# Splitting the experts' second product into two halves of its input rows, with the sums in two banks

**Profile.** How to read it: one execution, slowest core, us unless ns; L and a number is a source line. 1 busy time by engine, 2 the same in 40 slices (tenths; PEclk the granted TensorE clock), 3 DMA queues, 4 the chain that set the end, 5 groups by cost and what they waited for, 6 DMA issues and landing times.

```text
span 513.7 us, 8038 instructions
## 1 busy us (share of the span) xinstructions
PE 481.9 (94%) x2896; PEld 230.2 (45%) x2896; DVE 267.9 (52%) x527; ACT 241.6 (47%) x423; POOL 166.9 (32%) x179
## 2 busy tenths in 40 slices
PE   7898777999999998999989999999999999999995
PEld 6565445445554544543333434433443443434432
DVE  2988977143333483635846445454444455444443
ACT  2577645554554544344364444444444444344342
POOL 1000222143333235574416225315315505514500
PEclk9899788999999999999999999999999999999999
DMA  7700000000000008451450642561561463354200
GB/s 148 125 0 1 1 0 2 0 1 2 0 1 1 0 6 170 80 120 41 85 115 15 133 100 38 117 120 38 108 122 49 87 120 66 69 119 91 45 0 16
DMA packets 36421, 30.21 MB, mean 59 GB/s; under 512 B 17950, under 2 KB 36382, under 8 KB 36382
## 3 DMA queue, kind: packets, MB, share of 16 engines
q1 hardware_dynamic: 35802, 29.63, 29.1%
q10 hardware_dynamic: 580, 0.07, 0.1%
HBM read 27.79 MB, written 1.90 MB: 58 GB/s over the span
## 4 chain that ended last, share of the span: by engine, by line
PE 81%; DVE 9%; ACT 3%; issue 2%; DMA 2%; POOL 2%; SPq 1%; POOLq 0%; DVEq 0%
PE ps L747 21%; PE ps L759 18%; PE ps L748 13%; PE ps L641 7%; PE ps L652 6%; DVE th L861 2%; PE ps L770 2%; DMA db<-dt_d 2%; PE ps L549 1%; PE ps L684 1%; PE ps L577 1%; PE ps L516 1%; PE ps L587 1%; PE ps L521 1%; DVE band_a L893 1%
## 5 line engine op out<-in xcount | busy, mean ns | idle before, releaser
L1068 DVE TENSOR_TENSOR prod<-sil,ps 128x371 f32<-128x371 f32 x256 | 138.4, 541 | 153.7 <-ACT sil L459 141.7
L459 ACT ACTIVATE sil<-ps 128x371 f32<-128x371 f32 x256 | 122.6, 479 | 175.2 <-PE ps L748 172.0
L747 PE MATMUL ps<-x,w 64*128 64x371 f32 x512 | 196.6, 500 | 6.5 <-POOL db L303 3.4
L748 PE MATMUL ps<-db,w 64*128 64x371 f32 x512 | 195.0, 500 | 0.0
L303 POOL TENSOR_TENSOR db<-db,x 128x371 f32<-128x371 f32 x128 | 113.7, 926 | 163.9 <-DMA db<-dt_d 163.9
L747 PEld LDWEIGHTS ps<-x,w 64*128 64x128 f32 x512 | 83.9, 184 | 98.7 <-DVE prod L1068 89.1
L759 PE MATMUL ps<-prod,w_s 128*64 128x371 f32 x512 | 108.1, 501 | 0.4 <-DVE prod L1068 0.4
L748 PEld LDWEIGHTS ps<-db,w 64*128 64x128 f32 x512 | 83.9, 184 | 11.8
L411 ACT ACTIVATE att<-ps 108x742 f32<-108x742 f32 (+1 forms) x56 | 41.7, 786 | 36.6 <-PE ps L641 36.6
L759 PEld LDWEIGHTS ps<-prod,w_s 128*64 128x64 f32 x512 | 25.3, 134 | 65.3 <-issue 63.9
L641 PE MATMUL ps<-q_s,k_t 64*108 64x371 f32 (+1 forms) x224 | 44.2, 508 | 2.5 <-DVE q_s L952 1.5
(11 more groups left out here) (120 smaller groups left out, 364.4 us busy)
## 6 DMA issues: line engine op xcount, KB each, us to landing
db<-dt_d SPq DMA_DIRECT2D x30, 742.0 KB, 9.2
xk<-in_x SPq DMA_DIRECT2D x8, 192.0 KB, 3.8
out<-fin SPq DMA_DIRECT2D x8, 162.0 KB
db<-dt_d SPq DMA_DIRECT2D x2, 556.5 KB, 7.9
w<-in_L_ffn_w SPq DMA_DIRECT2D x4, 256.0 KB
w_s<-in_L_ffn_w SPq DMA_DIRECT2D x1, 512.0 KB
db<-dt_d SPq DMA_DIRECT2D x2, 185.5 KB, 4.1
dt_d<-d_t SPq DMA_DIRECT2D x8, 40.5 KB
```

The source lines that it names most:

```text
L459: nc.scalar.activation(sil[e % 2][:], ps[:, e % 2, 0:HALF], ACT.Silu).then_inc(sil_done, 1)
L747: nc.tensor.matmul(ps[:, k, 0:HALF], w12[up, p, k, :], x3[up, c * HALF:(c + 1) * HALF], start=True, stop=True)
L748: nc.tensor.matmul(ps[:, 2 + k, 0:HALF], w12[low, p, k, :], db[c % NDB][low, p, :], start=True, stop=True).then_inc(h_ready, 1)
L1068: tt(prod[e % NPROD][:], sil[e % 2][:], ps[:, 2 + e % 2, 0:HALF], ALU.mult).then_inc(prod_done, 1)
```

**Old kernel.**

- time, median of 3 runs: 514.91 us (512.23 to 516.66)
- profiled execution: time, span: 515.42 us, 513.7 us
- TensorE (PE) busy: 481.9 us, 94%
- VectorE (DVE), ScalarE (ACT) busy: 267.9 us (52%), 241.6 us (47%)
- share of the chain that ended last: PE 81%, DVE 9%, ACT 3%
- lines L747, L759, L748 of that chain: 21%, 18%, 13%
- VectorE product L1068, ScalarE silu L459: 541 ns and 479 ns each, 256 of each

**Reference program.**

```python
probs = jax.nn.softmax(logits, axis=-1)
top_probs, top_idx = jax.lax.top_k(probs, 2)
top_probs = top_probs / jnp.sum(top_probs, axis=-1, keepdims=True)
dispatch = jnp.sum(jax.nn.one_hot(top_idx, n_experts, dtype=x.dtype) * top_probs[..., None], axis=-2)
h1 = jnp.einsum('bsd,edh->bseh', x, w1)          # d = 64, h = 128
h2 = jnp.einsum('bsd,edh->bseh', x, w2)
hidden = jax.nn.silu(h1) * h2
expert_out = jnp.einsum('bseh,eho->bseo', hidden, w3)   # 128 -> 64
return jnp.einsum('bseo,bse->bso', expert_out, dispatch)
```

**Change tried.** The second product's four matmuls for a pair of experts use 64 of the 128 rows each: rows 0 to 63 sum into bank 4, rows 64 to 127 into bank 5. ScalarE copies bank 4 to `acc_f`, VectorE adds bank 5 to it, and a chunk's sum may start only when the one before has been taken out of both banks. The copy moves from behind the silu of expert 3 to that of expert 1.

```diff
         def y_out(c):
             act.wait_ge(w3_done, (c + 1) * NPE)
             since(act, fin_ps, c // 2)
-            act.copy(acc_f[:, c % 2 * HALF:(c % 2 + 1) * HALF], ps[:, 4 + c % 2, 0:HALF]).then_inc(y_sb, 1)
+            act.copy(acc_f[:, c % 2 * HALF:(c % 2 + 1) * HALF], ps[:, 4, 0:HALF]).then_inc(y_half, 1)
...
-                if c > 0 and e == 3:
+                if c > 0 and e == 1:
                     y_out(c - 1)
...
         def project(c, p):
             pe.wait_ge(prod_done, c * E + 2 * p + 2)
             if p == 0:
-                since(pe, y_sb, c - 1)
+                since(pe, y_sb, c)
...
             for k in range(2):
                 e = 2 * p + k
-                last = nc.tensor.matmul(ps[k * C:(k + 1) * C, 4 + c % 2, 0:HALF], w3_s[:, e, :], prod[e % NPROD][:],
-                                        start=(p == 0), stop=(p == NPE - 1))
+                for r in range(2):
+                    rows = slice(r * C, (r + 1) * C)
+                    last = nc.tensor.matmul(ps[k * C:(k + 1) * C, 4 + r, 0:HALF], w3_s[rows, e, :],
+                                            prod[e % NPROD][rows, :], start=(p == 0), stop=(p == NPE - 1))
             last.then_inc(w3_done, 1)
...
+        def halves_sum(c):
+            dve.wait_ge(y_half, c + 1)
+            a = acc_f[:, c % 2 * HALF:(c % 2 + 1) * HALF]
+            tt(a, ps[:, 5, 0:HALF], a, ALU.add).then_inc(y_sb, 1)
...
                 product(c, e)
+                if c > 0 and e == 1:
+                    halves_sum(c - 1)
...
+        halves_sum(NCH - 1)
         finish(NB - 1)
```

More of the change, by code:

```diff
@@ L153, in build @@
         sem(n) for n in ("gate_ps", "gate_sb", "b_init", "routed", "rw_ready", "disp_ready", "dt_ps", "dt_sb"))
+    y_half = sem("y_half")
     dt_stored = [sem(f"dt_stored{b}") for b in range(NB)]
```

**Outcome.** Run time went up by 0.58%.

The changed kernel took 518.62 us (median of 20 runs, 515.14 to 521.85), the kernel before 514.73 us (20 runs, 512.23 to 518.66). The ratio is 1.0058, 95% interval 1.0038 to 1.0078: 3.0 us slower (2.0 to 4.0). The changed kernel's 20 times lie in two groups, 7 from 515.14 to 516.68 us and 13 from 518.31 to 521.85, so that the medians stand 3.9 us apart and the means 3.1.

A forecast was written before the change was run, and what follows sets the result against it. The prediction took TensorE to bound the expert stage, with the gaps at shape changes staying. It summed 514.9 + 2.6 (extra starts) + 0.6 (last sum taken out) to 518 us, range 512 to 530.

The forecast's parts named there:

- Where the time is bound: Expert stage: TensorE's matmuls alone fill the chain of waits, one pair of experts every 2.23 us.
- The gap at a change of tile shape stays: Second product, expert stage: 64x64 tiles still differ in columns, so it keeps 0.77 us, some 0.15 us around two passes.
- Argument from the attention's query product: Attention: the 64*64 query product starts 0.41 us after 64*108 matmuls instead of 0.31, so changing columns alone costs the gap.
- The strongest way out named: Expert stage: only row changes cost the gap; up to 0.2 us a pair saved, about 490 us; over 1% faster 0.1.
- Four tiles run at once: Second product: eight recorded matmuls, four at a time, are two passes as before; called likely.
- Taking the sums out is free but for the last: Chunk changes: VectorE's 0.54 us for each of 16 chunks falls in idle time; only the last, 0.6 us, is exposed.
- Price of the extra starts: Second product: eight loads and starts in place of four add 0.02 us for each of 128 pairs, 2.6 us.

**Why the prediction was right.**

- **Where the time is bound: right.** The claim was that TensorE alone sets the pace of the expert stage. Its matmuls alone fill the chain of waits there from the fifth chunk on, one pair of experts every 2.22 us before and 2.23 after.
- **The gap at a change of tile shape stays: right, and it is the main cause of the outcome.** TensorE alternates between two products, and a pair of experts lost 0.35 us to gaps before: 0.15 around the second product (0.77 us for two passes of 0.31) and 0.20 in the first pass of the next first product (0.51 us instead of 0.31). The new second product has half the rows, the same as the first product, but its 64 columns still differ from 128, and it still took 0.78 us, with 0.51 behind it. Runs that took the rest apart show that the shape is what counts. With the second product widened to 64x128, the shape of the first, the gaps were gone (2.49 us a pair for eight passes); with the same width on 128 rows, where rows alone change, a pair took 2.89 us and the kernel 42.8 us more (597.15 against 554.31). With the first product cut into 64x64 tiles too, so that the shape never changes and nothing is added to the array's work, a pair took 2.03 us and the kernel 497.09 us, 3.8% under the kernel before. The change alone made one of the two products smaller and left the number of shape changes as it was. The Trainium skill, "TensorEngine Tiling (Array Packing)", Key Properties, says that a change of tiling mode, not just of tile, drains the engine; the traces here agree in that TensorE pauses at each change between its two products and not without one, and they add the price, 0.35 to 0.40 us for two changes.
- **Argument from the attention's query product: right.** That a change of columns alone costs the gap was read from the only 64*64 matmul of the old trace, which stood behind matmuls of 64*108 and started 0.41 us after them instead of 0.31. The strongest way out named was that this had been a wait for the keys, and that up to 0.2 us a pair would fall away. The changed kernel refutes that: its columns alone change, and the gaps stayed.
- **Four tiles run at once: right.** Eight recorded matmuls took 0.78 us with the gap; in the kernel with 64x128 tiles, where two run at a time, eight took 1.25 us without one.
- **Taking the sums out is free but for the last: right but for one chunk.** With the way out of the banks changed alone, the later chunks kept their 17.78 and 19.41 us between copies. By times that kernel cannot confirm it: 516.56 us, ratio 1.0028 (0.9992 to 1.0063), 1.6 us above the kernel before by medians, where 0.6 was expected. Not foreseen was the fourth chunk of tokens, where ScalarE's copy, now two experts earlier, holds up its own table loads and TensorE stands for 2.38 us instead of 1.61. At the end of the kernel 1.13 us lie between the last second product and the collection instead of 0.55: 0.6 us, as forecast.
- **Price of the extra starts: half as large.** Four more recorded matmuls a pair were to cost their starts. Forecast were 0.02 us a pair, 2.6 us in all; measured are 0.15 us for 16 pairs, 0.009 us each, 1.2 us in all.

The forecast of 518 us stood 3.1 us above the kernel before, and the measurement 3.0 (2.0 to 4.0). That the two agree so closely is partly luck: the starts were put 1.4 us too high, and what stood in for them was not forecast. The traces show 1.6 us more in the stage (1.2 for the starts, the rest mostly TensorE's longer waits in the first chunks) and 0.6 at the end, 2.2 us together. The remainder of about 0.8 us stays open. The trace after is of an execution 3.3 us under the median, so it need not hold it, and executions differ in the clock that TensorE was granted. Among those with a mean granted clock of 0.983 or more, the changed kernel had a median of 515.34 us (4 executions) and the kernel before 514.08 (9, beside the experiments), only 1.3 us apart. That points to more time at the lower clock in the others; whether the change brings it about no run shows.

**What to carry to other kernels.**

Count the changes of tile shape along TensorE's order, in rows and in columns, before tiling one product anew: a new shape for one of two alternating products gained nothing here while they still differed, and one shape for both took the whole gap away. In the trace such a change is seen where a weight load starts together with its matmul, 0.4 us after a matmul that streams for 0.31, whatever semaphore the profile names there. (A load that starts with its matmul is no proof by itself: in the kernel with 64x64 tiles throughout, one did so because it waited for VectorE.) When an instruction is moved on an engine with slack, look at what stands behind it there in every chunk, not only in the usual one. Then look for the loop that binds next: here silu and product over two buffers kept 0.17 us of the 0.35.

**What the runs showed of the hardware that was not expected.**

More starts cost less than their distance in the records. Starts within a pass lie about 0.01 us apart, yet two more in each of two passes cost 9 ns a pair, 2.3 ns each, and in the kernel with both products in 64x64 tiles the second product's eight took 0.62 us, no more than two bare passes. The Trainium skill, "TensorE: Matmul & The Clock Gate", Measured speedup vs the span model, gives about 4 ns for each further tile. By that figure the four further starts of 128 pairs come to 2.0 us, an estimate; the trace has 1.2.

In the kernel with the way out of the banks changed alone (the sums taken out as in the changed kernel, the second product as before), TensorE stood for 1.12 us in front of the last collection, and its 14 matmuls then took 2.23 us instead of 1.53, at a mean granted clock of 0.73. The changed kernel stood equally long, and its clock stayed at 1.00. The stretches (columns: stretch, length, busy time of PE, PEld, DVE, ACT, POOL, then granted clock, DMA share, GB/s), first of that kernel, then of the changed one:

```profile
508.80:512.50 3.70, 2.22 (x14) 2.03 (x14) 0.92 (x2) 0.44 (x1) 0.00 (x0) 0.73 0.00 0
```

```profile
506.80:510.00 3.20, 1.52 (x14) 1.38 (x14) 1.11 (x2) 0.45 (x1) 0.00 (x0) 1.00 0.00 0
```

So an equal pause at the end of the kernel can cost 0.7 us more in one execution than in another, part of the stretch being granted the lower of the two clock levels (1.2 of 2.4 GHz).

The same two traces show it inside the stage. Both stand for 2.4 us in the fourth chunk. Behind that stop the changed kernel ran on at full clock, with passes of 0.31 us; the other was granted half the clock, with passes of 0.61 us, and the time from its third copy to its fourth was 22.49 us against 20.90.

```profile
268.50:271.50 3.00, 3.00 (x10) 1.14 (x10) 0.60 (x2) 0.92 (x2) 0.75 (x1) 0.50 0.37 65
```

```profile
266.90:272.00 5.10, 5.10 (x36) 2.06 (x36) 2.89 (x6) 1.92 (x4) 2.47 (x3) 1.00 0.30 54
```
